# Expert numbers read four at a time into TensorE's registers, with the weight addresses worked out there

## What was changed

At tiles 0 and 4 of a pass one load brings four neighbouring numbers into registers, where before each tile had a load of its own. Right behind it the addresses of the weights of all four tiles are worked out in registers (`lower_ap`, five for a tile: w1, w3 and three parts of w2), twenty in all; the products then use the finished addresses. The first load stays behind the wait for the table, the second comes behind the second product of tile 3.

```diff
-                def expert(r):
-                    held[(g, r)] = pe.value_load(expert_at(g - 4, p, r), min_val=0, max_val=NE - 1)
+                def weights_of(e):
+                    up_w = [w[:, bass.ds(e, 1), :].rearrange("c a n -> c (a n)") for w in (w1_s, w3_s)]
+                    down_w = [w2_s[0:n, bass.ds(e, 1), c, :].rearrange("p a c -> p (a c)") for c, (o, n) in enumerate(HC)]
+                    for w in up_w + down_w:
+                        pe.lower_ap(w)
+                    return up_w, down_w
+
+                def experts(r):
+                    w, n = g - 4, 4
+                    at = exl[0:1, nth_last(w, r):nth_last(w, r) + n] if is_last(w) else exi[p][0:1, r:r + n]
+                    _, numbers = nc.values_load_multi_w_load_instructions(at, engines=[mybir.EngineType.PE], min_val=0, max_val=NE - 1)
+                    for i in range(n):
+                        held[(g, r + i)] = weights_of(numbers[i])
...
-                        expert(0)
-                    e = held[(g, r)]
+                        experts(0)
+                    (w1_e, w3_e), _ = held[(g, r)]
                     pe.wait_ge(S["xT"], k8 + r + 1)
-                    pe.matmul(h1_p[:, 0:HID], xT[q][:], w1_s[:, bass.ds(e, 1), :].rearrange("c a n -> c (a n)"),
-                              start=True, stop=True).then_inc(S["h1"], 1)
+                    pe.matmul(h1_p[:, 0:HID], xT[q][:], w1_e, start=True, stop=True).then_inc(S["h1"], 1)
...
-                    pe.matmul(h3_p[:, 0:HID], xT[q][:], w3_s[:, bass.ds(e, 1), :].rearrange("c a n -> c (a n)"),
-                              start=True, stop=True).then_inc(S["h3"], 1)
-                    if r < RING - 1:
-                        expert(r + 1)
+                    pe.matmul(h3_p[:, 0:HID], xT[q][:], w3_e, start=True, stop=True).then_inc(S["h3"], 1)
+                    if r % 4 == 4 - 1 and r < RING - 1:
+                        experts(r + 1)
...
-                    e = held.pop((g, r))
+                    _, w2_e = held.pop((g, r))
...
-                        last = pe.matmul(y_p[:, 0:C], hsT[r % 2][0:n, c, :], w2_s[0:n, bass.ds(e, 1), c, :].rearrange("p a c -> p (a c)"),
+                        last = pe.matmul(y_p[:, 0:C], hsT[r % 2][0:n, c, :], w2_e[c],
                                          start=c == 0, stop=c == 2)
```

## What the kernel has to compute

```python
probs = jax.nn.softmax(flat @ router_w.T, axis=-1)
tp, ti = jax.lax.top_k(probs, TOPK)                     # TOPK = 2 of NE = 8
...
for e in range(NE):                                     # HID = 341, C = 128
    hh = jax.nn.silu(flat @ w1[e].T) * (flat @ w3[e].T)
    out = out + weights[:, e:e + 1] * (hh @ w2[e].T)
return x + out.reshape(Bx, Tx, Cx)
```

## Baseline

| | |
|---|---|
| time, median of 3 (lowest to highest) | 1671.25 us (1670.6 to 1672.6) |
| span of the profiled execution | 1674.6 us |
| TensorE (PE) busy | 1438.9 us, 86% |
| weight loads (PEld) busy | 994.0 us, 59% |
| VectorE (DVE) busy | 1250.5 us, 75% |
| ScalarE (ACT) busy | 1151.5 us, 69% |
| GpSimd (POOL) busy | 931.7 us, 56% |
| TensorE idle ahead of the first up-projection (line 1151) | 48.9 us, of it 28.3 us for ScalarE's copy of xT |
| granted clock of TensorE, 400 to 1400 us | 1.00 |

### Its profile

The page is one execution under the profiler, slowest core; times in us unless marked ns, Lnnn a source line. Parts: engine busy times, 40 slices in busy tenths (PEclk is TensorE's granted clock), DMA queues, the critical chain, the costliest instruction groups (busy, mean ns, idle before and its releaser), DMA issues.

```text
span 1674.6 us, 38798 instructions
## 1 busy us (share of the span) xinstructions
PE 1438.9 (86%) x9942; PEld 994.0 (59%) x9942; DVE 1250.5 (75%) x4207; ACT 1151.5 (69%) x4422; POOL 931.7 (56%) x849
## 2 busy tenths in 40 slices
PE   5666888999999999999999999999999998775765
PEld 3434556666666666666666666666666665454543
DVE  4667778888878888888888888888888887545232
ACT  4676667777777778877777777777778775542322
POOL 2133546666666566666666666666666665445333
PEclk9989999999999999999999999999999999998887
DMA  6011212232322222322323322223223232122221
GB/s 177 16 40 46 42 30 58 58 60 56 60 52 56 56 55 57 58 42 55 60 58 59 59 57 59 54 54 58 57 56 59 41 60 44 25 37 44 28 35 18
DMA packets 158737, 87.58 MB, mean 52 GB/s; under 512 B 32661, under 2 KB 154173, under 8 KB 158269
## 3 DMA queue, kind: packets, MB, share of 16 engines
q0 software_dynamic: 46208, 34.51, 14.3%
q1 hardware_dynamic: 111357, 50.40, 11.9%
q10 hardware_dynamic: 960, 0.20, 0.1%
HBM read 41.65 MB, written 43.40 MB: 51 GB/s over the span
## 4 chain that ended last, share of the span: by engine, by line
PE 35%; DVE 15%; issue 9%; DMA 6%; POOL 4%; ACT 2%; SPq 1%; POOLq 0%; DVEq 0%; ACTq 0%
PE bank L1172 5%; DMA out<-ys,xt 5%; PE bank L1151 5%; PE bank L985 5%; PE bank L1155 4%; PE bank L1076 3%; PE bank L1165 3%; POOL routed L456 2%; PE bank L1095 2%; DVE hg L942 2%; PE bank L1138 1%; DVE ub L787 1%; PE bank L1101 1%; PE bank L1017 1%; DMA xt<-routed 1%
## 5 line engine op out<-in xcount | busy, mean ns | idle before, releaser
L472 POOL DMA_INDIRECT out<-ys,xt x264 | 420.3, 1592 | 436.1 <-DMA out<-ys,xt 214.1
L456 POOL DMA_INDIRECT routed<-fx,slot x256 | 262.0, 1023 | 173.0 <-issue 73.3
L1151 PE MATMUL bank<-w_s,xT 128*128 x528 | 221.2, 502 | 48.9 <-ACT xT L632 28.3
L1172 PE MATMUL bank<-w_s,hsT 128*128 (+1 forms) x1584 | 234.2, 285 | 19.6 <-ACT hsT L639 19.6
L1172 PEld LDWEIGHTS bank<-w_s,hsT 128*128 128x128 f32 (+1 forms) x1584 | 213.2, 196 | 58.3 <-issue 43.1
L942 DVE SCALAR_TENSOR_TENSOR hg<-sg,bank 128x341 f32<-128x341 f32 x264 | 133.7, 506 | 106.9 <-ACT sg L626 105.6
L575 ACT ACTIVATE p<-ub,nm 128x128 f32<-128x128 f32 x512 | 199.1, 399 | 14.4 <-DVE nm L792 14.4
L1155 PE MATMUL bank<-w_s,xT 128*128 x528 | 201.6, 464 | 0.9 <-DVE hu L950 0.9
L626 ACT ACTIVATE sg<-bank,xt 128x341 f32<-128x341 f32 x264 | 144.5, 547 | 78.7 <-PE bank L1151 78.0
L586 ACT ACTIVATE p<-bank,nm 128x128 f32<-128x128 f32 x512 | 180.8, 367 | 10.6 <-DVE nm L798 7.1
L638 ACT ACTIVATE hsT<-bank 128x256 f32<-128x256 f32 x264 | 103.2, 391 | 99.4 <-PE bank L1165 97.0
(11 more groups left out here) (182 smaller groups left out, 3136.4 us busy)
## 6 DMA issues: line engine op xcount, KB each, us to landing
xt<-routed SPq DMA_DIRECT2D x264, 65.5 KB, 1.9
xT_in<-in_xt SPq DMA_DIRECT2D x32, 256.0 KB
xs<-in_x SPq DMA_DIRECT2D x32, 256.0 KB, 3.4
out<-bs SPq DMA_DIRECT2D x32, 256.0 KB, 2.3
out<-ys,xt POOLq DMA_INDIRECT x264
routed<-fx,slot POOLq DMA_INDIRECT x256, 2.4
w_s<-in_w SPq DMA_DIRECT2D x2, 1364.0 KB
adj<-in_adj SPq DMA_DIRECT2D x32, 64.0 KB
```

Source lines behind the costliest of these rows:

```text
L456: pool.indirect_dma_start(routed, bass.IndirectOffsetOnAxis(slot[p][:, i:i + 1], 0), fx[i // GB][p][:, i % GB, :], None).then_inc(S[f"sc{p ...
L472: pool.indirect_dma_start(out_rows, bass.IndirectOffsetOnAxis(xt[r][:, C:C + 1].bitcast(I32), 0), ys[r][:], None, compute_op=ALU.add, **bo ...
L1151: pe.matmul(h1_p[:, 0:HID], xT[q][:], w1_s[:, bass.ds(e, 1), :].rearrange("c a n -> c (a n)"), start=True, stop=True).then_inc(S["h1"], 1)
L1172: last = pe.matmul(y_p[:, 0:C], hsT[r % 2][0:n, c, :], w2_s[0:n, bass.ds(e, 1), c, :].rearrange("p a c -> p (a c)"), start=c == 0, stop=c ...
```

## Timing with the edit

Run time went up by 9.5%.

The kernel became slower by almost a tenth: 1832.01 us (median of 4, 1829.26 to 1839.88) against 1671.92 us, a ratio of 1.0955 with a 95% interval of 1.0924 to 1.0986. The profiled execution spans 1829.6 us, against 1674.6 us before.

The account below looks back on a forecast made before the run. The prediction took a pass as bound partly by TensorE, partly by the chain through VectorE. Tile 0 +0.5 us, tile 3 +0.5 and products -0.4 gave +0.6 us a pass, about 28 times: +17 us, 1688 us, range 1656 to 1708.

Parts of the forecast that it names:

- +0.6 us a pass: Net cost over one pass of eight expert tiles, times about 28 full passes: +17 us.
- The direction: Whole kernel: slower at chance 0.55, faster 0.33, within 0.2% 0.12.
- the price of the register work: TensorE's sequencer, twice a pass: one load, four checks and twenty addresses take 1.8 us if nothing is folded together.
- 0.5 us of stall behind tile 3: Behind tile 3: 1.8 us of register work exceed 1.41 us of queued work by 0.4, taken as +0.5 us.
- 28 passes: Whole kernel: the net cost of a pass was counted for about 28 full passes, giving +17 us.
- The strongest way to a faster kernel: Burst folded and hidden behind queued products, 0.1 us a tile saved: 0.5 us a pass less, about 1657 us; faster 0.33.
- What the waits absorbed: TensorE's later waits in the pass, 0.45 and 0.43 us, should absorb about 0.8 us of tile 0's stall.
- gave back 0.4 us a pass: At the products: address work behind a wait removed, at most 0.1 us a tile, half of that over eight tiles.
- +1.3 us ahead of tile 0: Ahead of tile 0: the burst takes some 1.3 us more than the single load and address; +0.5 us left after absorption.

## Review

### Why the prediction was wrong

It said 1688 us, with a range of 1656 to 1708, from a sum of +0.6 us a pass; the kernel took 1832.01 us. The direction was right, the size wrong by about eight times. What failed is the price of the register work, 1.8 us where 2.8 were measured and so 0.5 us of stall behind tile 3 where there were 1.8, and the fall of the clock behind the stalls, which the sum left out altogether. Between 400 and 1400 us a pass grew from 45.18 to 50.12 us (from one first product of tile 0 to the next, means of 21 and 19 passes), +4.94 us. Over 33 passes that is 163 us; the measured difference is 160 us. The prediction counted 28 passes, but the stalls came in all 33.

**The main cause** is that the register work for four tiles stands in one uninterrupted stretch in TensorE's stream, twice a pass: 2.8 us from the load to the next product, longer than the work that the engine has queued (0.2 us of a transposition ahead of tile 0, 1.41 us of products behind tile 3). It leaves TensorE idle for about 2.6 us ahead of tile 0 and 1.8 us behind tile 3, and in more than half of the cases its clock falls to the lower level right behind or, at tile 3, about a microsecond later. What shows it is the same change with the numbers read one at a time, each tile's addresses still worked out ahead in registers: it took 1678.58 us, 1.0005 times the kernel before (0.9973 to 1.0038). There the sequencer does more in all, about 8 x 1.05 = 8.4 us a pass against 2 x 2.8 = 5.6 us, yet each piece of 1.05 us fits behind the 1.41 us of a tile's two products. What counts here is not how much register work there is but how much of it comes in one piece.

**The stretch was priced by adding durations.** The prediction took 0.30 us for the load, 4 x 0.15 us for the checks and 20 x 0.046 us for the addresses, 1.8 us. The trace after shows that even fewer operations, nine for the addresses instead of twenty, take 2.8 us: their durations are 0.06 to 0.08 us, but they start 0.14 us apart, and the checks 0.3 us apart. So the stall ahead of tile 0 grew by 2.0 us (0.63 to 2.62 a pass), not by 1.3. The spacing could have been read before the change: at one tile 0 the load started at 900.5 us and the product at 901.33, 0.8 us, for operations of 0.58 us (0.366 + 0.151 + 0.018 + 0.046). The strongest way to a faster kernel was to be that the work is folded into few operations and hides behind the queued products; it was folded, and did not hide.

**The stall behind tile 3 was taken as half a microsecond.** It was to be the 1.8 us less the 1.41 us of queued products, a little more for a sequencer not fully ahead. The load started at 942.5 us, 0.4 us after the first of these products, and the stretch ended at 945.28; the idle time was 1.74 us, and 1.8 us in the mean of the passes. With the first stretch alone, the numbers of tiles 4 to 7 read one by one, the kernel took 1775.24 us, 1.0563 times the kernel before on the same chip, against 1.0955 for the whole change: the second stretch is worth 3.9%, some 60 us.

**What the waits absorbed was about right.** The prediction let TensorE's later waits take up 0.8 us of the first stall. Over the passes between 400 and 1400 us the two stalls together grew by 3.8 us a pass (2.0 and 1.8), while TensorE's idle time grew by 2.8, from 2.99 to 5.79: 1.0 us came out of other waits. Two of them, before the change 0.55 us a pass for VectorE to empty the product with w2 of the tile before and 0.22 for ScalarE's copy of the transposed gated result, are gone in these passes. This step held; the stalls were too large for it.

**Nothing was saved at the products.** The prediction gave back 0.4 us a pass, because the first up-projection took 0.84 us and the second 0.74, and laid half of the difference to the address work. With ready addresses the two still take 0.84 and 0.74 us in the tiles where they did, at full clock. Nor was the difference there in every tile before the change, with the addresses worked out at the products; a later tile of the pass had 0.74 us for its first up-projection:

```profile
925.08 0.74 PE L1151 MATMUL bank<-w_s,xT 128*128 x2
```

So the 0.1 us was no price of address work. The difference was read into the rows without a row that said so.

**The clock was not foreseen at all.** Behind a stall the same products took 1.50 and 1.34 us, at a granted clock of 0.50, the 1.2 GHz level of 1.2 and 2.4. Over the passes that start between 400 and 1400 us it fell behind 15 of the 20 stalls ahead of tile 0 and behind 11 of the 20 at tile 3. Equal work in passes with and without it tells its price: 18.89 against 17.56 us in the first stretch, 32.18 against 30.43 in the other. That makes 1.3 x 15/20 + 1.75 x 11/20 = 1.9 us a pass, and 33 times that is 64 us, close to the 66.4 us by which TensorE was busy longer with the same products. The Trainium skill says in "TensorE: Matmul & The Clock Gate", section "What's actually happening", that a gate passes the clock at full or at half rate by how busy the engine has lately been; the trace agrees on the two rates, with 0.50 in the slow stretch and 1.00 in the passes where the clock held, and all 26 falls between 400 and 1400 us stand behind the two stalls.

So the sum was +1.3 us ahead of tile 0 less 0.8 absorbed, +0.5 us behind tile 3 and -0.4 us at the products. The traces show +2.0 us less 1.0 absorbed, +1.8 us, nothing, and 1.9 us for the clock: 4.7 us, against 4.94 measured. With the load of four alone, its addresses worked out at the products, the stalls were 1.5 and 0.6 us and the kernel took 1749.57 us, 1.0418 times the kernel before. A pass there was 1.9 us longer than before (47.11 us), and more than half of that is again the clock: it fell in 15 of 21 passes, each time for some 1.6 us (18.08 against 16.46 us from tile 0's first product to the product behind tile 3). What stays open is why it falls behind one stall and not behind an equal one in another pass; the runs give only how often. That the idle time is what brings it down is read from the passes of all runs; the run that was to show it by filling part of the stretch did not, since the clock went on falling there.

### What to carry to other kernels

Register work between products was hidden here while it was shorter than the work queued ahead of it (1.05 us behind 1.41 us of products), and stalled the engine where it was longer (2.8 us behind the same 1.41). Spread such work in pieces over the stream instead of gathering it, even if gathering means fewer operations. Price such a piece by the distance between the starts of its operations, or from the start of the load to the next product, never by adding durations. Where a stall as long as these (1.4 us and more) enters a busy TensorE stream, add the slower products that may follow to its price: 1.3 to 1.8 us for each fall of the clock here.

### What the runs showed that I had not expected

The clock fell even behind stalls of about 1.5 us: with the load of four alone it fell behind tile 0's stall in 15 of 21 passes, all 21 with 1.44 to 1.61 us put down to issue and 0.4 us of waiting for ScalarE one short transposition earlier. With the first stretch of the change alone (2.58 to 2.77 us) it fell in all 21. With 0.82 to 0.93 us (one number at a time) or 0.57 to 0.76 us (before) it did not fall once in 22 passes each. Filling part of a long stretch with products did not help: with the idle time cut to 1.4 us the clock still fell in 11 of 20 passes, the kernel took 1846.65 us, 1.0994 times the kernel before, and the added products delayed the real one.

Twenty weight addresses became nine register operations, so counting expressions in the source overstated the operations by a factor of two, while the price of each was understated by a factor of three (0.046 us against 0.14).
